# A four-layer kernel: the stage in front of the scan rebuilt, the FFN weights' sums and quantisation moved

### What does this kernel compute?

```python
# layer 1: hidden = ctx (4,256,128), z = layernorm(x)
x = einsum(in_proj_w, hidden)              # 256 channels
u = silu(causal_conv(x, 4 taps) + conv_b)
x_dbl = einsum(x_proj_w, u)                # dt_lo (8 rows), B (16), C (16)
delta = softplus(dt_proj_w @ dt_lo + dt_proj_b)
state = state * exp(delta * A) + delta * u * B     # scan over time, 16 states
y = (sum over states of state * C + D * u) * silu(z)
# layer 2: a BitLinear FFN (w1, then w2); its weights are quantised
scale = 1 / clip(mean(abs(w)), 1e-5)
w_q = clip(round(w * scale), -1, 1) / scale
# layer 3: attention over ctx (queries and keys from ctx); layer 4: top-8 of 64 experts
```

### What does the change do?

In front of the scan, the weights' absolute sums, their total and their quantisation go. The order of loads changes: convolution vectors come by ScalarE's queue, the FFN weights are asked for once x has landed. Delta is computed as the reference does, through the eight rows of dt_lo (its bias as a ninth), instead of through a product of both matrices; B, C and dt_lo come out of one product. Both chunks are worked on separately, and the adding of bias to q and k moves from VectorE to ScalarE. TensorE multiplies a constant, into banks whose content is not used, between its own products there. Chunk 1's delta is finished in scan step 0, and step 0's delta*u*B is done by VectorE. In the scan, ScalarE sums half a weight matrix in each of steps 9, 13, 17 and 21; TensorE totals them in step 25. GpSimd quantises after its last tail product, the tail of the last step being VectorE's, and TensorE and ScalarE turn the weights before and after they turn y.

```diff
-        w1q, w2q = (b.bitcast(BF16) for b in wraw)
+        w1q, w2q = (part(area, 4352 + 1024 * i, 1024, BF16) for i in range(2))
...
-        xpT = small[:, 176:368].rearrange("p (k c) -> p k c", k=NH)
+        xpT = lb[7][:, 256:512].rearrange("p (k c) -> p k c", k=NH)
...
-        dtxT = lb[7][:, 256:768].rearrange("p (k e) -> p k e", k=NH)
+        bcs = g2[:, 0:512].bitcast(BF16)
+        dtT = lb[7][0:DR + 1, 0:DI]
+        dt_lo = lb[6][0:DR + 1, :]
+        soft = [lb[2], part(area, 4352, 1024)]
+        abs_out = part(area, 4352, 1024)
...
+            sp.wait_ge(loaded["x"], 16)
...
-            sp.wait_ge(loaded["vectors"], 16 * 10)
...
-            pool.wait_ge(s["wmean_ready"], 1)
-            for i, (raw, q) in enumerate(((w1_raw, w1q), (w2_raw, w2q))):
-                st.link(pool.tensor_scalar(raw, raw, wscale[:, i:i + 1], ROUND, ALU.mult, ALU.add))
-                pool.tensor_scalar(q, raw, -ROUND, 1.0, ALU.add, ALU.mult).then_inc(s["wquant"], 1)
...
+                if m == 0:
+                    continue
...
             hc_tail(STEPS - 2)
-            hc_tail(STEPS - 1)
+            pool.wait_ge(s["wmean_ready"], 1)
+            for i, (raw, q) in enumerate(((w1_raw, w1q), (w2_raw, w2q))):
+                st.link(pool.tensor_scalar(raw, raw, wscale[:, i:i + 1], ROUND, ALU.mult, ALU.add))
+                pool.tensor_scalar(q, raw, -ROUND, 1.0, ALU.add, ALU.mult).then_inc(s["wquant"], 1)
...
+            prev = {}
+            convolve(0, 0)
+            convolve(0, 1)
+            v.wait_ge(s["turned_ps"], 4)
+            v.wait_ge(s["consts"], 2)
+            raw = ps[:, 3, 0:128].rearrange("p (k c) -> p k c", k=NH)
+            st.add(v.tensor_copy(xpT[:, :, 0:DR], raw[:, :, 0:DR]))
+            for g in range(3):
+                st.add(v.tensor_copy(xpT[:, :, 32 * g + 32:32 * g + 64], raw[:, :, DR:DR + 32]))
+            v.tensor_copy(dtT[0:DR, :], ps[0:DR, 3, 128:384]).then_inc(s["wT"], 1)
+            v.wait_ge(s["sq"], 1)
+            inverted = st.add(v.reciprocal(rstd, rstd))
+            convolve(0, 2)
+            st.wait(inverted)
+            v.scalar_tensor_tensor(out=nbias, in0=mv[:, :, 0], scalar=-1.0, in1=rstd, op0=ALU.mult, op1=ALU.mult).then_inc(s["stats"], 1)
+            convolve(0, 3)
+            for k in range(TAPS):
+                convolve(1, k)
...
+            def split_bc(c):
+                cols = slice(512 * c, 512 * c + 512)
+                r1 = lb[5][:, cols]
+                v.wait_ge(s["bc_hi"], c + 1)
+                st.link(v.tensor_tensor(r1, bank(c), bcs[:, cols], ALU.subtract))
+                st.add(v.tensor_copy(bcs[64:96, cols], r1[64:96, :]))
+                st.link(v.tensor_copy(bcs[96:128, cols], r1[96:128, :]))
+                v.tensor_tensor(bcs[96:128, cols], r1[96:128, :], bcs[96:128, cols], ALU.subtract).then_inc(s["bc"], 1)
+            def rounding_of(c):
                 v.wait_ge(s["eneg"], c + 1)
+                st.link(v.tensor_scalar(pair(soft[c]), pair(lb[c]), 1.0, None, ALU.add))
+                st.link(v.scalar_tensor_tensor(out=pair(soft[c]), in0=pair(soft[c]), scalar=-1.0, in1=pair(lb[c]), op0=ALU.add, op1=ALU.subtract))
+            def positive_part(c):
+                v.wait_ge(s["dpre_ps"], c + 1)
+                st.link(v.scalar_tensor_tensor(out=pair(soft[c]), in0=both(c), scalar=0.0, in1=pair(soft[c]), op0=ALU.max, op1=ALU.subtract))
+            def whole_delta(c):
                 v.wait_ge(s["lnp"], c + 1)
+                v.tensor_tensor(halves(delta, c), halves(delta, c), pair(soft[c]), ALU.add).then_inc(s["delta_ready"], 1)
+            split_bc(0)
+            rounding_of(0)
+            positive_part(0)
+            v.sem_inc(s["bc"], 1)
+            split_bc(1)
+            v.memset(bank(0, 2).rearrange("p (s l) -> p s l", l=L)[:, :, 0:1], 0.0).then_inc(s["sequence_starts"], 1)
+            rounding_of(1)
+            whole_delta(0)
+            v.wait_ge(s["delta_ready"], 1)
+            v.tensor_tensor(halves(du, 0), halves(delta, 0), halves(u, 0), ALU.mult).then_inc(s["du_ready"], 1)
+            positive_part(1)
+            v.sem_inc(s["bc"], 1)
+            v.wait_ge(s["du_ready"], 1)
+            v.wait_ge(s["b_copied"], 1)
+            v.tensor_tensor(pair(lb[2]), bsb[0].unsqueeze(1).broadcast_to([P, NH, 512]), halves(du, 0), ALU.mult).then_inc(s["dbu"], 1)
...
+                if m == 0:
+                    whole_delta(1)
+                if m == 27:
+                    v.wait_ge(s["wtot"], 1)
+                    st.link(v.tensor_scalar(wmean, ps[:, 6, 0:2], 1.0 / (FF * DM), 1e-5, ALU.mult, ALU.max))
+                    v.reciprocal(wscale, wmean).then_inc(s["wmean_ready"], 1)
                 if m == DS:
                     take_y(0)
                 v.wait_ge(s["scan"], m + 1)
-                v.wait_ge(s["c_copied"], m + 1)
+                v.wait_ge(s["cmat"], m + 1)
+                if m < STEPS - 1:
+                    v.wait_ge(s["c_copied"], m + 1)
                 if m >= 2:
                     v.wait_ge(s["ysum"], m - 1)
-                v.tensor_tensor(pair(lb[6 + m % 2])[:, :, 0:HEAD], bank(7)[:, 0:HEAD].unsqueeze(1).broadcast_to([P, NH, HEAD]), pair(lb[4 + m % 2])[:, :, 0:HEAD], ALU.mult).then_inc(s["hc"], 1)
+                n = HEAD if m < STEPS - 1 else 512
+                v.tensor_tensor(pair(lb[6 + m % 2])[:, :, 0:n], bank(7)[:, 0:n].unsqueeze(1).broadcast_to([P, NH, n]), pair(lb[4 + m % 2])[:, :, 0:n], ALU.mult).then_inc(s["hc"], 1)
...
-            act.wait_ge(loaded["ffn"], 16 * 4)
-            for i, raw in enumerate((w1_raw, w2_raw)):
-                act.activation(big[:, 4096:6144], raw, ACT.Abs, accum_out=wsum[:, i:i + 1]).then_inc(s["wabs"], 1)
-                act.wait_ge(s["wabs"], i + 1)
...
+            def take_qk(i):
+                act.wait_ge(s["qk_ps"], i + 1)
+                act.activation((qT, kT[:, :])[i], bank(2 * i, 2), ACT.Identity, bias=(bq, bk)[i]).then_inc(s["qk"], 1)
+            def take_xdbl(c):
+                act.wait_ge(s["xdbl_ps"], c + 1)
+                act.copy(dt_lo[0:DR, 512 * c:512 * c + 512], bank(c)[0:DR, :]).then_inc(s["dt_lo"], 1)
+                act.copy(bcs[:, 512 * c:512 * c + 512], bank(c)).then_inc(s["bc_hi"], 1)
+            def magnitude(c):
+                act.wait_ge(s["dpre_ps"], c + 1)
+                st.link(act.activation(pair(lb[c]), both(c), ACT.Abs))
+            def decaying(c):
+                act.activation(lb[c], lb[c], ACT.Exp, scale=-1.0).then_inc(s["eneg"], 1)
+            act.wait_ge(s["stats"], 2)
+            z_silu(range(2))
+            act.wait_ge(loaded["vectors"], 16 * 5)
+            take_qk(0)
             conv_silu(0)
+            take_qk(1)
+            take_xdbl(0)
+            z_silu(range(2, 4))
             conv_silu(1)
+            z_silu(range(4, NT))
+            magnitude(0)
+            decaying(0)
+            take_xdbl(1)
             st.link(act.activation(Aneg, Aneg, ACT.Exp))
             st.link(act.mul(Aneg, Aneg, -1.0))
+            magnitude(1)
+            decaying(1)
             for c in range(2):
                 act.wait_ge(s["eneg"], c + 1)
+                act.activation(delta[:, :, 512 * c:512 * c + 512], pair(lb[c]), ACT.Ln, bias=1.0).then_inc(s["lnp"], 1)
+            def weight_sums(i):
+                if i == 0:
+                    act.wait_ge(loaded["ffn"], 16 * 4)
+                w, half = i // 2, i % 2
+                st.link(act.activation(abs_out, (w1_raw, w2_raw)[w][:, 1024 * half:1024 * half + 1024], ACT.Abs, accum_out=wsum[:, 2 * half + w:2 * half + w + 1]))
+                act.sem_inc(s["wabs"], 1)
...
+                if m in (9, 13, 17, 21):
+                    weight_sums((m - 9) // 4)
...
+            for g in range(4):
+                take_weights(g)
             variance_root(0)
...
+            def keep_warm(at, n):
+                for _ in range(n):
+                    pe.matmul(bank(at), warm.broadcast_to([P, P]), warm.broadcast_to([P, 512]), start=True, stop=True)
...
+            pe.wait_ge(s["wT"], 2)
+            pe.wait_ge(s["qk"], 1)
+            pe.wait_ge(s["xin"], 2 * NH)
+            pe.wait_ge(loaded["taps"], 16 * 4)
+            keep_warm(4, 9)
             for c in range(2):
+                if c == 1:
+                    keep_warm(4, 4)
                 pe.wait_ge(s["u_ready"], NH * (c + 1))
+                for k in range(NH):
+                    ins = pe.matmul(bank(c), xpT[:, k, :], u[:, k, c * 512:(c + 1) * 512], start=k == 0, stop=k == NH - 1)
+                ins.then_inc(s["xdbl_ps"], 1)
+                keep_warm(4, 3)
+                pe.wait_ge(s["dt_lo"], c + 1)
                 for h in range(NH):
+                    ins = pe.matmul(bank(6 - 2 * c + h), dtT[:, h * P:(h + 1) * P], dt_lo[:, c * 512:(c + 1) * 512], start=True, stop=True)
+                ins.then_inc(s["dpre_ps"], 1)
+            def turn_weights(g):
...
+                if m == 25:
+                    pe.wait_ge(s["wabs"], 4)
```

(155 more changed lines are left out.)

51 lines of the change are left out of this document (10 added, 41 removed).

### Where does the old version spend its time?

One profiled execution on the slowest core, in us unless ns is written; L12 is line 12 of the kernel. 1 busy time (PEld: TensorE's weight loads), 2 busy tenths in 40 slices (PEclk: granted clock), 3 DMA queues, 4 the chain that ended last, 5 costly groups with the idle time before them and its releaser, 6 DMA issues.

```text
span 510.3 us, 8241 instructions
## 1 busy us (share of the span) xinstructions
PE 353.2 (69%) x1731; PEld 246.2 (48%) x1734; DVE 384.6 (75%) x1022; ACT 270.7 (53%) x641; POOL 257.8 (51%) x237
## 2 busy tenths in 40 slices
PE   5556587777777336559833199999999999997000
PEld 3223132322333113337722188888898899886000
DVE  3789798999999879889679755666665676667932
ACT  3759766664765158672309355666566555544000
POOL 6240889996997115330000577666622304564773
PEclk9878599998999865767755589999999999999555
DMA  8998999000000010000290279889876768788344
GB/s 234 314 326 289 383 388 387 4 1 1 0 1 0 1 42 0 1 0 1 78 314 21 66 217 279 264 273 277 258 224 191 243 208 268 241 266 258 94 128 119
DMA packets 62880, 84.98 MB, mean 167 GB/s; under 512 B 7578, under 2 KB 42098, under 8 KB 62834
## 3 DMA queue, kind: packets, MB, share of 16 engines
q1 hardware_dynamic: 56370, 65.57, 39.0%
q0 software_dynamic: 6464, 18.91, 13.4%
HBM read 48.67 MB, written 35.78 MB: 165 GB/s over the span
## 4 chain that ended last, share of the span: by engine, by line
PE 47%; DVE 22%; ACT 9%; issue 8%; DMA 6%; POOL 4%; POOLq 2%; SPq 1%; ACTq 0%; DVEq 0%
PE ps L1361 15%; PE ps L1379 10%; PE ps L1169 6%; DVE big L556 4%; PE ps L1342 3%; DMA g<-in_L_ffn_w_dram 3%; PE ps L1370 3%; POOLq L431 2%; DMA wgate<-in_L_ffn_w_gate_dram 2%; DVE big L568 2%; ACT area L1041 2%; POOL big L393 2%; DVE big L477 2%; PE ps L1157 2%; PE ps L1275 1%
## 5 line engine op out<-in xcount | busy, mean ns | idle before, releaser
L425 POOL DMA_INDIRECT area<-y_dram,g x64 | 61.3, 958 | 67.6 <-DVE g L789 39.3
L438 POOL DMA_INDIRECT w<-y_dram,g x64 | 60.5, 945 | 68.9 <-PE ps L1361 39.2
L393 POOL TENSOR_TENSOR big<-w,big 128x1024 f32<-128x1024 f32 x32 | 75.2, 2351 | 26.0 <-DVE big L522 21.3
L556 DVE TENSOR_TENSOR_SCAN big<-ps,big 128x1024 f32<-128x1024 f32 x32 | 72.9, 2279 | 4.1 <-ACT ps L937 2.8
L1169 PE MATMUL ps<-big,ident 128*128 128x512 f32 x128 | 65.4, 624 | 2.6 <-POOL big L380 1.8
L1379 PE MATMUL ps<-g,area 96*128 96x256 f32 x202 | 61.6, 386 | 1.6 <-DMA g<-in_L_ffn_w_dram 1.5
L1361 PE MATMUL ps<-w,big 128*128 x256 | 52.9, 330 | 0.0
L1361 PE MATMUL ps<-w,area 128*128 128x192 f32 x252 | 51.7, 327 | 0.4 <-ACT area L1062 0.3
L839 DVE SCALAR_TENSOR_TENSOR area<-ps,big,area 128x96 f32<-128x96 f32 x64 | 20.3, 318 | 38.3 <-ACT area L1068 34.3
L1068 ACT ACTIVATE area<-ps 128x96 f32<-128x96 f32 x127 | 31.7, 250 | 29.6 <-PE ps L1361 29.1
L1361 PEld LDWEIGHTS ps<-w,area 128*128 128x128 f32 x252 | 43.8, 189 | 5.0 <-ACT area L1062 1.9
(11 more groups left out here) (258 smaller groups left out, 753.4 us busy)
## 6 DMA issues: line engine op xcount, KB each, us to landing
y_dram<-w SPq DMA_DIRECT2D x2, 8192.0 KB, 34.7
y_dram<-area SPq DMA_DIRECT2D x64, 256.0 KB, 3.4
w<-in_L_ffn_w_dram SPq DMA_DIRECT2D x16, 768.0 KB, 9.5
g<-in_L_ffn_w_dram SPq DMA_DIRECT2D x101, 96.0 KB
ctxT<-in_L_ffn_w_dram SPq DMA_DIRECT2D x26, 96.0 KB
area<-in_L_ffn_w_dram SPq DMA_DIRECT2D x2, 1024.0 KB, 10.6
xt<-in_x_dram SPq DMA_DIRECT2D x1, 1024.0 KB, 5.9
y_dram<-area SPq DMA_DIRECT2D x1, 1024.0 KB, 5.5
```

Source lines behind the costliest of these rows:

```text
L393: pool.tensor_tensor(pair(lb[2 + m % 2]), bsb[m % 2].unsqueeze(1).broadcast_to([P, NH, 512]), du[:, :, 512 * c:512 * c + 512], ALU.mult).t ...
L425: pool.indirect_dma_start(g_buf[j % GATHERS], None, rows, bass.IndirectOffsetOnAxis(ap=idx[:, j:j + 1], axis=0)).then_inc(gathered[j % GAT ...
L438: pool.indirect_dma_start(picks[q], None, y_dram, bass.IndirectOffsetOnAxis(ap=slot[:, n:n + 1], axis=0)).then_inc(picked[t], 16)
L556: v.tensor_tensor_scan(lb[4 + m % 2], bank(2 * (m % 2), 2), lb[2 + m % 2], 0.0, ALU.mult, ALU.add).then_inc(s["scan"], 1)
```

### How fast was the old version?

| what | value |
|---|---|
| median of 3 runs | 510.4 us (509.14 to 510.41) |
| the profiled execution's own time | 512.02 us |
| its span in the profile | 510.3 us |
| first scan instruction starts | 55.37 us |
| last scan instruction starts | 163.50 us |
| busy: TensorE / VectorE / ScalarE / GpSimd | 353.2 / 384.6 / 270.7 / 257.8 us |
| mean granted clock of TensorE | 0.838 |

### What was predicted before the run?

In front of the scan a serial chain, not one engine's load, was taken to bind the kernel. Scan start 9.9 us earlier less 4.5 us given back made 5.4 us faster: 505.0 us predicted, range 500.5 to 509.0.

### Did it help?

New time over old: 0.9849, so faster.

The kernel after takes 502.85 us (median of 4 runs, 501.73 to 504.76); the kernel before, run beside it, 510.03 us. The ratio is 0.9849, with a 95% interval of 0.9802 to 0.9897: 7.2 us less. The profiled execution of after took 504.76 us itself, the highest of its four, and its span is 503.0 us against 510.3.

What follows compares the result with a forecast made beforehand.

Steps and rivals of the forecast that it cites:

- ScalarE's series ends later: Between convolution and scan: ScalarE does z, q and k, Abs, Exp and Ln in series and ends TensorE's waits.
- The front: Stretch before the scan: without weight sums and quantisation there, the first scan starts near 45.5 us, 9.9 us earlier.
- end near 25.5 us: Convolution's second half: undisturbed and directly following the first, it ends near 25.5 us instead of 33.9, 8.4 us earlier.
- 20 us to the scan: From convolution's end to first scan: some 20 us expected, 21.5 before; delta pipelined by halves, ScalarE still in series.
- Constant products on TensorE (fillers): Before the scan: fillers keep TensorE's clock up, credited little since ScalarE ends those waits; no size given.
- Work moved into the scan: In the scan: second half of delta in step 0 (1.2 us) and four weight sums (1 us) given back.
- The second half of delta in step 0: Scan step 0: this work now stands on VectorE inside the step, 1.2 us given back.
- the four weight sums on ScalarE: In the scan: sums of about 1 us each partly fill ScalarE's idle time, 1 us given back.
- The scan's end: At the scan's end: VectorE stretched by GpSimd's quantisation, 2 us, and the last step's full product, 0.3 us.
- 2 us of stretch: Scan's end: GpSimd quantises about 8.7 us while VectorE takes y out, gates it and starts normalisation; 2 us lost.
- the last full product: Last scan step: its full product costs 0.3 us.
- The forecast slower outcome: Whole kernel: tail stretched 5 us and more, sums cost 4 us, front stays at 50 us; 516 us; slower 0.07.

### Why was the prediction right?

**Main cause.** The gain comes mostly from GpSimd no longer quantising beside VectorE's convolution. Before, the second half of the convolution took from 22.28 to 33.87 us, 11.6 us; after, from 18.74 to 23.71, 5.0 us: 6.6 us less in a stretch that was on the path to the first scan before. After, it no longer is: ScalarE's series ends later, as the prediction had it. In the kernel before, holding the quantisation until the convolution was done, with nothing else changed, gave a ratio of 0.9884 (0.9831 to 0.9936), 506.85 us against 512.54; its first scan started 3.7 us earlier, and another 2.4 us were lost to the same contention in the work on delta, where the quantisation then fell. By these figures about 6 us of the 9.85 come from it (an estimate, 3.7 + 2.4). Moving all of the weights' work and nothing else brought 6.2 us, so the other 3.65 came with the rebuilt order. Putting comparable GpSimd work beside the convolution of the changed kernel stretched it again: the first scan started 5.5 us later, and the ratio was 0.9944 (0.9917 to 0.9970) where the change has 0.9849.

**What the stretch depends on.** The products that were stretched read both operands from SBUF. With the quantisation held back in the kernel before, an addition that read PSUM kept its 1.28 us beside it, while a rounding step on SBUF alone went from 1.23 to 2.78 us. The Trainium skill's page "SBUF — State Buffer", section "Who interferes with whom", says that a VectorE instruction with two SBUF inputs contends with a GpSimd instruction that reads SBUF, and that one with at most one SBUF input, outside the two-port modes, does not. By that rule the scan and the product with C go free at the scan's end and the gate does not. The traces agree: 2.28 us for the scan, as before; 1.22 us for the product, as an undisturbed VectorE operation of that size with one operand in PSUM takes in front of the scan (33.94 us); 1.73 us for the gate against 1.22 undisturbed. The order of starts counts too: with the weights' work moved alone, the gate started 0.15 us before a GpSimd pass and kept 1.24 us, and the pass was stretched. Two operands in SBUF are not the only case, though. The first tap reads one full-size operand, from SBUF, and its pair took 2.64 us beside the quantisation and 0.98 without. Whether it is the page's exception, an instruction in a two-port mode, no run shows.

**The front, forecast 9.9 us, measured 9.85.** The mechanism was right; that the total is right to 0.1 us is luck, for two sizes in it were off and cancel. The prediction left the first half of the convolution where it was, let the second follow it directly, and so had it end near 25.5 us; it ended at 23.7. The first half began at 12.90 instead of 15.37 us, 2.5 us earlier: ScalarE copies the convolution's input from 10.65 instead of 13.47 us on, and the product of both matrices, which VectorE copied out at 14.35 us ahead of the first tap, is gone. From its start to the second half's first tap it took 5.8 us where the prediction had 5.0 (15.37 to 20.35), since VectorE now does other small work in between. From there I allowed 20 us to the scan; it took 21.8, and 21.5 before. So the stage between convolution and scan did not get shorter than before. In its old order it would have got longer: with the weights' work moved alone, it took 23.3 us (25.87 to 49.17), and its scan started 3.65 us later than with the whole change.

**Constant products on TensorE (fillers), credited little.** Right. With them the granted clock is 1.00 from 19 to 32 us, without them 0.69 and 0.50; yet the kernel without them has a ratio of 0.9854 (0.9801 to 0.9907), and its scan started 0.6 us earlier. The fillers stood in TensorE's queue ahead of the product they were to speed up, and delayed it by 0.77 us, where the clock gave 0.82.

**Work moved into the scan, forecast 2.2 us without the last step's product, measured 1.65.** The scan from first to last start took 109.78 us after and 108.13 before. The second half of delta in step 0 cost what was expected: that step took 4.31 us instead of 3.20. The other term, 1 us for the four weight sums on ScalarE, was too high: with the weights' work moved alone, every step from 6 to 25, the four with a sum among them, takes the same as before to within 0.02 us. What the forecast left out is the scale: step 27, in which VectorE turns the weights' total into it, and the step behind it lost 0.24 and 0.44 us. The rest nearly cancels. One step later in the scan took 4.10 instead of 3.19 us, one early step went from 4.19 to 3.19 and another from 4.89 to 4.47. They do not come from the weights' work: the same three steps take 4.02, 3.19 and 4.55 us in the kernel before with the quantisation held back, which has none of it in the scan. Their cause is open.

**The scan's end, forecast 2.3 us (2 us of stretch and 0.3 us for the last full product), measured 0.77.** This is the term of the sum that was mis-sized. The prediction carried the convolution's stretch over to VectorE's work there, taking y out, gating it and starting the normalisation (its row there shows GpSimd's product alone), without asking where the operands lie. Of the work that meets the quantisation only the gate reads both from SBUF, and it lost 0.5 us; the normalisation begins at 165.27 us, after GpSimd has ended (163.08). The last full product cost 0.26 us. At the addition to x the profile is 7.4 us ahead where 5.4 were forecast: 1.5 of these 2 us lie here, the other 0.55 in the scan. The forecast slower outcome, which stretched the whole end by 5 us and more, fails at the same place, and also where it let the sums cost 4 us and the scan start at 50 us.

After the addition to x, which comes 7.43 us earlier, nothing was gained or lost: the span ends 7.3 us earlier.

### What carries over to other kernels?

Before work is moved beside another engine, ask of each instruction it will meet whether its operands come from SBUF or PSUM: here GpSimd's passes more than doubled SBUF-to-SBUF products of VectorE and left the ones that read PSUM alone. Ask also which of the two starts first. An off-path engine can therefore lengthen the path with no semaphore between them; in the trace it shows as the same line with two durations, here 4.06 and 9.02 us. Fillers that keep an engine's clock up take time of their own: here they delayed the product they were to speed up by 0.77 us, and it was 0.82 us faster.

### What did the runs show that was not expected?

The contention goes both ways. In scan step 0 of the kernel after, GpSimd's tail product met VectorE's addition of delta, both on SBUF, and it was GpSimd that waited:

```profile
47.73 1.31 DVE L527 TENSOR_TENSOR big<-big,area 128x1024 f32<-128x1024 f32 x1
...
47.92 1.71 POOL L381 TENSOR_TENSOR big<-area,big 128x256 f32<-128x256 f32 x1
```

The addition took 1.31 us (1.23 undisturbed), the tail product 1.71 us instead of 0.73, ending 0.59 us after the addition did. The one that started first nearly kept its pace.

In the kernel after, with its constant products (fillers) and without them, TensorE's granted clock goes by what TensorE did just before, whether that was slow real work or fillers: without fillers it is back at 0.93 from 32 to 36 us, after the x_dbl products had run at 0.50 from 27 to 32 us; with fillers, after an idle stretch, it is 0.62 there. 0.50 and 1.00 are its two levels, 1.2 and 2.4 GHz.
